# Sorted experts: the first layer is made turned, from a copy of the tile's weights

## What was changed

The first layer is computed with the weights as the stationary operand and the turned rows as the moving one, so that its result comes out turned: gate in columns 0 to 127 of the bank and up in 128 to 255, with the expert's hidden units on the partitions. The second turning, its copy on VectorE and one round of the loop are gone. ScalarE reads the expert's place into a register of its own and copies the tile's weights (128 x 512) to one of two buffers, two tiles ahead; the first layer takes them from there.

```diff
+        tile_gu = [t[:] for t in cT]
...
-            def expert_up(t, at):
+            def expert_up(t):
                 b, n = begin("sc", "gu", t)
                 pe.wait_ge(drained[b], n - 1)
                 pe.wait_ge(*emptied("xt", t))
-                for c in range(C):
-                    last = mm(bank[b][:, 0:2 * EI], xtT[t % 3][:, c * P:(c + 1) * P], Wgu[:, c, bass.ds(at, 2 * EI)],
-                              start=c == 0, stop=c == C - 1)
+                pe.wait_ge(picked_gu, t + 1)
+                for i in two:
+                    for c in range(C):
+                        last = mm(bank[b][:, i * P:(i + 1) * P], tile_gu[t % 2][:, c, i * EI:(i + 1) * EI],
+                                  xtT[t % 3][:, c * P:(c + 1) * P], start=c == 0, stop=c == C - 1)
                 last.then_inc(filled[b], 1)
-
-            def turn_hidden(t):
...
             def expert_down(t, at):
...
-                pe.wait_ge(*emptied("ht", t))
+                pe.wait_ge(*emptied("gu", t))
...
-            for t in range(-2, TILES + 2):
+            for t in range(-2, TILES + 1):
                 if 0 <= t < TILES:
-                    expert_up(t, at[t])
+                    expert_up(t)
                 if 0 <= t + 1 < TILES:
                     at[t + 1] = pe.value_load(who_at[0:1, t + 1:t + 2], min_val=0, max_val=(E - 1) * D)
                 if t + 2 < TILES:
                     turn_tile(t + 2)
                 if t >= TILES:
-                    shared_up(AHEAD, 0, (t - TILES,))
-                if 0 <= t - 2:
-                    expert_down(t - 2, at[t - 2])
-                if 0 <= t - 1 < TILES:
-                    turn_hidden(t - 1)
+                    shared_up(AHEAD, 0)
+                if 0 <= t - 1:
+                    expert_down(t - 1, at[t - 1])
...
-                v.tensor_tensor(ht[t % 3], sgt[t % 2], bank[b][:, EI:2 * EI], ALU.mult).then_inc(drained[b], 1)
-
-            def hidden_turned(t):
...
-                v.tensor_copy(htT[t % 3], bank[b][:, 0:P]).then_inc(drained[b], 1)
+                v.tensor_tensor(htT[t % 3], sgt[t % 2], bank[b][:, P:2 * P], ALU.mult).then_inc(drained[b], 1)
...
-            for t in range(TILES + 2):
+            for t in range(TILES + 1):
                 if t < TILES:
                     hidden_gated(t)
-                if 0 <= t - 2:
-                    tile_out(t - 2)
-                if 0 <= t - 1 < TILES:
-                    hidden_turned(t - 1)
+                if 0 <= t - 1:
+                    tile_out(t - 1)
...
+            def pick_weights(t):
+                at = act.value_load(who_at[0:1, t:t + 1], min_val=0, max_val=(E - 1) * D)
+                a(tile_gu[t % 2], Wgu[:, :, bass.ds(at, 2 * EI)], ACT.Copy).then_inc(picked_gu, 1)
+
             def hidden_silu(t):
...
-                a(sgt[t % 2], bank[b][:, 0:EI], ACT.Silu).then_inc(sgt_done, 1)
+                a(sgt[t % 2], bank[b][:, 0:P], ACT.Silu).then_inc(sgt_done, 1)
...
+            act.wait_ge(tab_done, 3)
+            act.wait_ge(s_wgu, 16)
             for t in range(-2, TILES):
                 if 0 <= t:
                     hidden_silu(t)
                 if t + 2 < TILES:
                     copy_out(xtT[(t + 2) % 3], "xt", t + 2)
+                    pick_weights(t + 2)
```

More of the change, by code:

```diff
@@ L186, in program @@
         xtT = [flat[r // 2][:, (r % 2) * D:(r % 2 + 1) * D] for r in range(3)]
-        ht = [flat[2][:, r * EI:(r + 1) * EI] for r in range(3)]
         htT = [flat[3][:, r * P:(r + 1) * P] for r in range(3)]
+        tile_gu = [t[:] for t in cT]
         sgt = [pT0[1][:, r, :] for r in two]
@@ L270, in program @@
         s_routed = [sem(f"s_routed{p}") for p in range(PAIRS)]
-        s_kept, kept_hidden = sems("s_kept kept_hidden")
+        s_kept, kept_hidden, picked_gu = sems("s_kept kept_hidden picked_gu")
         s_keep = [sem(f"s_keep{r}") for r in two]
@@ L718, in expert_up @@
                 pe.wait_ge(*emptied("xt", t))
-                for c in range(C):
-                    last = mm(bank[b][:, 0:2 * EI], xtT[t % 3][:, c * P:(c + 1) * P], Wgu[:, c, bass.ds(at, 2 * EI)],
-                              start=c == 0, stop=c == C - 1)
-                last.then_inc(filled[b], 1)
-            def turn_hidden(t):
[L725 to L728, removed]
+                pe.wait_ge(picked_gu, t + 1)
[3 more added lines that the diff above has]
+                                  xtT[t % 3][:, c * P:(c + 1) * P], start=c == 0, stop=c == C - 1)
+                last.then_inc(filled[b], 1)
             def expert_down(t, at):
@@ L1282, in hidden_gated @@
                 dve.wait_ge(sgt_done, t + 1)
-                v.tensor_tensor(ht[t % 3], sgt[t % 2], bank[b][:, EI:2 * EI], ALU.mult).then_inc(drained[b], 1)
-            def hidden_turned(t):
-                b, n = spot["ht", t]
-                dve.wait_ge(filled[b], n)
-                v.tensor_copy(htT[t % 3], bank[b][:, 0:P]).then_inc(drained[b], 1)
+                v.tensor_tensor(htT[t % 3], sgt[t % 2], bank[b][:, P:2 * P], ALU.mult).then_inc(drained[b], 1)
             def tile_out(t):
```

## The program it belongs to

```python
def _L1_ffn_ref(hidden_states, gate_weight, w_gate, w_up, w_down, ...):   # H 256, I 128, E 8, TOP_K 2
    ...
    g = jnp.einsum('th,eih->tei', x, w_gate)
    u = jnp.einsum('th,eih->tei', x, w_up)
    hmid = jax.nn.silu(g) * u
    y = jnp.einsum('tei,ehi->teh', hmid, w_down)
    routed_out = jnp.einsum('te,teh->th', combine, y)
    out = (routed_out + shared_out).reshape(b, s, h)
```

## Where the time went without the edit

| what | value |
|---|---|
| time, median of 3 runs | 775.46 us (774.58 to 775.52) |
| span of the profiled execution | 771.1 us |
| TensorE busy, whole span | 743.9 us (96%) |
| VectorE / ScalarE / GpSimd busy | 540.9 / 415.1 / 332.9 us |
| stretch 650 to 735 us: TensorE, VectorE, ScalarE, GpSimd busy | 83.53, 57.26, 31.25, 47.28 of 85.00 us |
| granted TensorE clock there | 1.00 |
| first layer (L720): 156 matmul passes | 40.4 us busy |
| second turning (L728): 39 | 10.7 us busy |

### Profiler output for the unedited kernel

How to read it: one execution, slowest core, us unless ns; L and a number is a source line. 1 busy time by engine, 2 the same in 40 slices (tenths; PEclk the granted TensorE clock), 3 DMA queues, 4 the chain that set the end, 5 groups by cost and what they waited for, 6 DMA issues and landing times.

```text
span 771.1 us, 16963 instructions
## 1 busy us (share of the span) xinstructions
PE 743.9 (96%) x5960; PEld 608.3 (79%) x5960; DVE 540.9 (70%) x1461; ACT 415.1 (54%) x1236; POOL 332.9 (43%) x461
## 2 busy tenths in 40 slices
PE   8999999999899999999999999999999999999997
PEld 7887777776688888887788787777877768878885
DVE  4666787888664543558777777778898888766645
ACT  3445677777532222237777766776666776333320
POOL 2323333434233311244222326567778855725540
PEclk9999999999999999999999999999999999999999
DMA  8903244220274555710000003000000001245538
GB/s 308 385 4 80 74 115 112 78 77 2 66 198 132 150 153 154 188 24 1 2 1 2 2 1 125 14 15 15 16 14 30 28 30 49 91 123 162 164 110 307
DMA packets 67042, 69.46 MB, mean 90 GB/s; under 512 B 22448, under 2 KB 57648, under 8 KB 65936
## 3 DMA queue, kind: packets, MB, share of 16 engines
q1 hardware_dynamic: 63552, 59.03, 25.3%
q0 software_dynamic: 3408, 9.34, 3.6%
HBM read 38.96 MB, written 29.40 MB: 89 GB/s over the span
## 4 chain that ended last, share of the span: by engine, by line
PE 66%; DVE 16%; POOL 8%; issue 6%; ACT 2%; DMA 1%; SPq 0%; POOLq 0%; DVEq 0%
PE pj L379 10%; PE pj L372 8%; PE pj L466 8%; PE ov L541 7%; PE sc L528 7%; PE sc L455 6%; POOL routed_y L1834 5%; PE ov L477 4%; DVE mx L1028 4%; PE pj L366 4%; DVE pT L1035 3%; PE sc L673 2%; PE sc L450 2%; PE ov L379 2%; ACT pr L1562 1%
## 5 line engine op out<-in xcount | busy, mean ns | idle before, releaser
L1562 ACT ACTIVATE pr<-sc,mx 128x128 f32<-128x128 f32 x768 | 216.7, 396 | 85.3 <-DVE mx L1028 83.2
L1028 DVE TENSOR_REDUCE mx<-sc 128x4 f32<-128x512 f32 x192 | 125.6, 682 | 27.1 <-PE sc L455 25.8
L466 PE MATMUL pj<-idn,pr 128*128 128x128 f32 x768 | 121.8, 283 | 7.5 <-ACT pr L1562 2.4
L466 PEld LDWEIGHTS pj<-idn,pr 128*128 128x128 f32 x768 | 84.1, 141 | 46.1 <-issue 26.1
L1035 DVE COPY pT<-pj 128x512 f32<-128x512 f32 x128 | 87.5, 685 | 22.7 <-PE pj L466 22.5
L1752 POOL TENSOR_SCALAR ve<-mv 128x2 f32<-128x2 f32 x40 | 13.7, 342 | 156.3 <-DVE mv L957 155.8
L1582 ACT ACTIVATE hT<-sc,vecs 128x256 f32<-128x256 f32 x64 | 30.3, 474 | 90.3 <-PE sc L528 90.3
L541 PE MATMUL ov<-W,hT 128*128 128x256 f32 x256 | 61.3, 382 | 1.4 <-DVE hT L1122 1.4
L528 PE MATMUL sc<-xnT,W 128*128 128x256 f32 x256 | 60.9, 381 | 0.0
L1777 POOL TENSOR_SCALAR kM<-kraw,vecs 128x256 f32<-128x256 f32 x64 | 34.5, 553 | 51.8 <-ACT kraw L1545 51.8
L1545 ACT ACTIVATE pT<-pj 128x512 f32<-128x512 f32 (+1 forms) x72 | 41.7, 589 | 28.1 <-PE pj L466 27.7
(11 more groups left out here) (229 smaller groups left out, 1509.5 us busy)
## 6 DMA issues: line engine op xcount, KB each, us to landing
sorted_x<-more_xT SPq DMA_DIRECT2D x15, 1152.0 KB, 7.4
kM<-sorted_x SPq DMA_DIRECT2D x39, 129.0 KB, 2.1
cT<-in_ctxT SPq DMA_DIRECT2D x16, 256.0 KB, 3.5
pr<-kept_at SPq DMA_DIRECT2D x32, 128.0 KB, 3.2
pT<-kept_at SPq DMA_DIRECT2D x32, 128.0 KB, 3.3
W<-in_w SPq DMA_DIRECT2D x2, 1024.0 KB, 14.1
cT<-in_ctx SPq DMA_DIRECT2D x8, 256.0 KB, 3.8
W<-in_w_gu SPq DMA_DIRECT2D x1, 2048.0 KB, 8.4
```

Source lines behind the costliest of these rows:

```text
L466: last = tr(bank[b][:, i * S:(i + 1) * S], pr[n % 4][:, i, :], idn[:])
L1028: v.tensor_reduce(mx[n % 4][:], four(b), AX.X, ALU.max, negate=True).then_inc(mx_done, 1)
L1562: last = a(pr[n % 4][:, i, :], bank[b][:, i * S:(i + 1) * S], ACT.Exp, bias=mx[n % 4][:, i:i + 1])
```

## A guess before measuring

TensorE was taken to pace the tile loop, with ScalarE's work fitting beside it. From 775.5 us, 39 tiles saving 0.09 us each took off 3.5, start and end about cancelling: 772.0 us, between 769.5 and 783.0.

## On the chip

Run time stayed within half a per cent, down by 0.38%.

The changed kernel takes 771.91 us (median of 20 runs, 769.32 to 773.32) against 775.06 us for the kernel before in the same comparison (20 runs, 771.34 to 776.72): ratio 0.9962, 95% interval 0.9951 to 0.9974. That is about 3 us, or 0.4%, faster; single runs of one kernel lie 4 to 5.4 us apart. The profiled execution took 771.75 us, its span is 769.8 us.

What follows compares the result with a forecast made beforehand.

Steps and rivals of the forecast that it cites:

- The tile: TensorE's tile loop: the 0.11 us second turning goes, 8 narrow passes add 0.02 us, so 1.63 us becomes about 1.54.
- The loop: Tile loop over the whole stage: 39 tiles save about 0.09 us each, 3.5 us in all.
- Start and end: Stage's start pays about 1 us for the first weight copy; its end, one stage shorter, gives about as much back.
- Which engine leads: Tile loop: ScalarE's weight copy ends near 1.5 us if the read overlaps the token copy; TensorE still leads, barely.
- The way to a slower kernel: ScalarE in the tile loop: read waits for the running copy, 1.91 us a tile, 786 us; any slower outcome given 0.29.
- The read itself: ScalarE's read of the expert's offset into a register: estimated at some 0.6 to 0.7 us from SyncE issues.

## Looking back

### Why the prediction was right

The main cause of the measured outcome: TensorE paces the tile loop, and the second turning was a slot of 0.11 us in it. The tile went from 1.63 to 1.54 us, and the kernel from 775.06 to 771.91 us. With the first layer put back to its old form and the turning simply left out, the tile was 1.51 us and the kernel took 768.12 us, 0.9922 of the kernel before; so the gain is the turning's slot and its round of the loop, and the new form of the first layer, needed to do without the turning, gives some of it back: 0.03 us a tile and 1 us at the start.

- **The tile.** I put it at 1.54 us, from the turning's 0.11 us less 0.02 us for 8 narrow passes in place of 4 wide ones. Measured: 1.54 us, with the 8 passes at 0.89 us where the 4 had taken 0.87. The row of a 128-column layer early in the kernel (8 passes, 1.05 us) had the same lengths as the new first layer (1.05 us), so it was the right one to price from. Twice as many weight loads cost no more than these 0.02 us (0.03 against the variant with the old form and no turning); their records now cover 56.13 of the 58.92 us of the loop, and how much room is left no run shows.
- **The loop.** 39 tiles at 0.09 us, 3.5 us, was the sum; the 38 distances between first layers gave 2.54 us in the profiled executions. Some 0.7 us of the difference are two tiles of 1.96 and 1.80 us, which the sum did not have. Both waited for their rows. At the first, the chain of waits of the changed kernel holds a tile load of 3.95 us, of a median of 2.1:

```profile
713.02 3.95 DMA kM<-sorted_x
```

  The likely reason is the shorter tile itself. Most loads of the loop are issued 4.1 us ahead of their turning in the kernel before and 3.8 us ahead in the changed one. The longest load before took 3.6 us, and none held TensorE there. The weight copy is not needed for it: with the copy taken out of all but two tiles, a load of 3.87 us made a tile of 1.89 us, and with the first layer in its old form and no copy at all, one of 3.74 us made a tile of 1.81. This rests on one profile of each kernel.

- **Start and end.** I expected about 1 us lost at the start, for the first weight copy, and as much won at the end, for the round that goes. Measured: 1.07 us lost (the first weight copy stands behind the first token copy and a register read) and 1.12 won (the last scatter starts 4.43 us after the last first layer, before 5.66). With the first two weight copies put ahead of the token copies the start fell from 2.12 to 0.91 us, and before the change it was 1.05; so the wait for that copy was the loss.
- **Which engine leads.** I said that TensorE would still lead ScalarE, which gets the weight copy and a register read, but barely. With ScalarE's copy and read taken out of all but two tiles, ScalarE idled 0.94 us a tile and the tile stayed at 1.55 us, the time at 0.9960 of the kernel before: TensorE leads. "Barely" was too narrow: with a second register read of 0.56 us a tile ScalarE does pace the loop, but at 1.66 us a tile, only 0.12 more.
- **The way to a slower kernel.** It put all pieces of ScalarE (silu, token copy, register read, weight copy) in a row, 1.91 us a tile, for 786 us; the range ended at 783.0, so it left its own strongest rival out. They do not stand in a row: the register read runs while the token copy is being executed, so that 0.25 us of its 0.56 shows, 0.63 us after the token copy has started. With two reads the row sum would be 0.28 + 0.38 + 2 x 0.56 + 0.63 = 2.41 us, and 1.66 was measured. The read itself I had put at 0.6 to 0.7 us, from two SyncE issues that span 1.43 us with a read between them; less two issues of 0.34 us each that leaves 0.75, so the estimate was lower than its row. On ScalarE a read took 0.56.

That the predicted 772.0 us and the measured 771.91 agree to 0.1 us is partly luck: the sum started from 775.5 us, where the kernel before took 775.06 in the comparison; the loop gave 2.54 us in the profile and not 3.5; and the stretch ahead of it, with the same instructions, differed by 1.29 us between two executions.

### What to carry to other kernels

When one engine's timeline has no gap, a removed instruction is worth its distance to the next start, not its duration (the turning lasted 0.27 us and was worth 0.11). To see whether a second, nearly full engine would take over, take its new work out, and then add to it: the idle time in the trace (0.06 us here) can be less than the room it has (a further read of 0.56 us lengthened the tile by only 0.12). When a loop gets shorter, look at the loads that had just enough lead before. And compare two executions from the instruction where the change begins, as the part ahead of it can differ by more than a third of the effect.

### What the runs showed of the hardware

- Eight float32 passes of 128 columns, each with a new 128x128 weight load, take 0.89 us, 0.111 us each, though one load is shown with 0.19 us and one pass with 0.28: loads run behind the passes even where the weights change with every pass. The Trainium skill, "TensorE: Matmul & The Clock Gate", section LDWEIGHTS (loading the stationary operand), gives a load's time in ns as its columns / 1.2, 107 ns for 128 columns as an estimate. The spacing of the pairs is within 4% of that, the record of a single load (0.19 us) is not; and as the passes of a turning, with 128 columns too, start 0.11 us apart as well, the spacing does not single out the load.
- A register read on ScalarE costs 0.56 us by itself and shows 0.25 us of it behind a token copy of 0.38 us. The Trainium skill, "Advanced Engine Details and Errata", section Sequencer Loop, says that engine instructions are pushed into a queue, and that others can be read and queued while a control instruction is executed. The overlap in this trace is of that kind: from the token copy's start to the weight copy's start it is 0.63 us, where copy and read in a row would be 0.38 + 0.56 = 0.94.
- A loop with a shorter tile leaves its loads less time. In all four kernels with a tile of 1.51 to 1.54 us, with the weight copy and without it, one to three tile loads of 3.5 to 4.3 us (median 2.1 or 2.2) held TensorE, and their tiles grew by up to 0.7 us. In the two kernels with a tile of 1.63 and 1.66 us none did, in one profile each. Why single loads take so long is not shown.
